# A Mamba scan's last three states taken by channel chunk, with the row broadcasts and two waits reordered

**Profiler page.** The page is one execution under the profiler, slowest core; times in us unless marked ns, Lnnn a source line. Parts: engine busy times, 40 slices in busy tenths (PEclk is TensorE's granted clock), DMA queues, the critical chain, the costliest instruction groups (busy, mean ns, idle before and its releaser), DMA issues. The chain is left out here.

```text
span 371.1 us, 6059 instructions; the slowest of 8 cores (365.7 to 371.1 us)
## 1 busy us (share of the span) xinstructions
PE 302.3 (81%) x2433; PEld 173.6 (47%) x2433; DVE 205.0 (55%) x321; ACT 119.2 (32%) x258; POOL 88.6 (24%) x71
## 2 busy tenths in 40 slices
PE   1899997956975868787789899999989849779993
PEld 1764475632432523343367444444544414747562
DVE  5999965899998879999958221112211211110113
ACT  1101153799885656775303210000010000000012
POOL 1000022016699995666602000000000000000000
PEclk9999998955999989999999899999999987998998
DMA  7999601999995080300007999999999999999970
GB/s 185 294 328 230 129 2 45 306 319 340 349 340 213 0 256 2 127 0 0 2 0 224 301 364 317 343 335 341 347 343 348 339 345 333 333 325 343 344 250 24
DMA packets 12180, 86.89 MB, mean 234 GB/s; under 512 B 1596, under 2 KB 2348, under 8 KB 3640
## 3 DMA queue, kind: packets, MB, share of 16 engines
q1 hardware_dynamic: 11996, 86.39, 71.4%
q10 hardware_dynamic: 156, 0.11, 0.1%
HBM read 86.27 MB, written 0.22 MB: 233 GB/s over the span
## 5 line engine op out<-in xcount | busy, mean ns | idle before, releaser
L600 PE MATMUL psum<-flow,ident 128*128 128x432 f32 x128 | 57.8, 577 | 16.1 <-POOL flow L843 15.6
L843 POOL TENSOR_TENSOR flow<-flow,c_row 128x864 f32<-128x864 f32 x31 | 62.4, 2017 | 31.8 <-DVE flow L965 31.3
L965 DVE TENSOR_TENSOR_SCAN flow<-decay,psum 128x864 f32<-128x864 f32 x32 | 62.5, 1953 | 1.1
L1387 DVE TENSOR_TENSOR share<-psum,owner 128x288 f32<-128x288 f32 x16 | 7.3, 457 | 77.6 <-PE psum L1290 77.6
L1341 ACT ACTIVATE ys<-psum 128x192 f32<-128x192 f32 x16 | 5.3, 330 | 139.6 <-PE psum L1282 139.6
L763 ACT ACTIVATE decay<-dt,a_neg 128x280 f32<-128x280 f32 x96 | 43.5, 518 | 16.7 <-DVE flow L965 12.0
L600 PEld LDWEIGHTS psum<-flow,ident 128*128 128x128 f32 x128 | 23.4, 201 | 37.2 <-POOL flow L843 22.1
L951 DVE TENSOR_TENSOR psum<-dtu,psum 128x864 f32<-128x864 f32 x32 | 34.0, 1062 | 6.9 <-PE psum L580 4.3
L1236 PE MATMUL psum<-early_slots,xs 128*16 128x384 f32 x252 | 32.7, 506 | 0.6 <-PEq L1042 0.6
L1369 DVE COPY rows<-psum 128x384 f32<-128x384 f32 x16 | 8.9, 558 | 40.5 <-PE psum L1236 40.5
L1282 PE MATMUL psum<-early_slots,rows 128*32 128x192 f32 x504 | 27.5, 345 | 3.9 <-DMA early_slots<-in_experts 3.9
(11 more groups left out here) (218 smaller groups left out, 397.1 us busy)
## 6 DMA issues: line engine op xcount, KB each, us to landing
early_slots<-in_experts SPq DMA_DIRECT2D x42, 1152.0 KB, 30.0
late_slots<-in_experts SPq DMA_DIRECT2D x12, 1152.0 KB, 22.1
middle_slot<-in_experts SPq DMA_DIRECT2D x6, 1152.0 KB, 29.6
early_slots<-in_x_rest SPq DMA_DIRECT2D x3, 1512.0 KB, 19.7
w_slot<-in_experts SPq DMA_DIRECT2D x2, 1152.0 KB, 36.1
late_slots<-in_experts SPq DMA_DIRECT2D x2, 768.0 KB, 34.9
early_slots<-in_x_rest SPq DMA_DIRECT2D x2, 756.0 KB, 19.7
pack<-in_pack SPq DMA_DIRECT2D x1, 1201.5 KB
```

The lines of the kernel that those rows point to most:

```text
L600: last = nc.tensor.matmul(bank(mem, Y_BANK[d] + a, HALF), mem.ident, half(mem.flow[u % FLOWS], a), start=n == 0, stop=n == NS - 1)
L843: nc.gpsimd.tensor_tensor(chunks(mem.flow[u % FLOWS]), chunks(mem.flow[u % FLOWS]), mem.c_row[u % C_ROWS].unsqueeze(1).broadcast_to([128, ...
L965: nc.vector.tensor_tensor_scan(tile[:, order], mem.decay[u % DECAYS][:, order], in_psum()[:, order], 0.0, ALU.mult, ALU.add).then_inc(scan ...
```

**Timings so far.**

| what | value |
|---|---|
| time, median of 3 runs | 373.76 us (372.8 to 375.52) |
| profiled execution, its own time | 372.91 us |
| span of the profiled core (slowest of 8) | 371.1 us |
| spans of the eight cores | 365.7 to 371.1 us |
| TensorE busy | 302.3 us (81%) |
| VectorE busy | 205.0 us (55%) |
| ScalarE busy | 119.2 us (32%) |
| GpSimd busy | 88.6 us (24%) |
| VectorE scans (line 965) | 32, 62.5 us, mean 1953 ns |
| VectorE products with the B row (line 951) | 32, 34.0 us, mean 1062 ns |
| GpSimd products with the C row (line 843) | 31, 62.4 us, mean 2017 ns |

**Reference program.**

```python
def step(hst, inp):
    u_t, dt_t, B_t, C_t = inp
    dA = jnp.exp(dt_t[:, :, None] * A)
    hst = hst * dA + (dt_t * u_t)[:, :, None] * B_t[:, None, :]
    y = jnp.einsum('bdn,bn->bd', hst, C_t)
    return (hst, y)
...
y = jnp.swapaxes(ys, 0, 1) + u * D
y = y * jax.nn.silu(z)
return y @ out_w.T
```

**Modification.** Units 29 to 31 no longer stand for one state and three channel chunks each, but for one channel chunk and the last three states (13, 14, 15 of direction two). Their three C rows are spread and copied three units ahead, in turn with the ordinary ones, into the SBUF of the fourth `flow` buffer, and from unit 24 on the ring of `flow` has three buffers. Their three B rows are spread at once into the two adjacent PSUM banks that held the B row and the C row, after all C rows have been copied. A chunk's `y` is complete after its unit, so there are three gates instead of two: the first ahead of the last scan, the second behind it. The last C product is shared by GpSimd (one state) and VectorE (two). All 16 output products of direction one and the residual are placed within units 18 to 29 (four units have two), and those of direction two follow chunk by chunk. In every unit `state_in` waits for the scan before it first and for the B row second; it was the other way round.

```diff
+WHOLE_UNITS = 2 * NS - CH
+ROWS = [*range(27), 29, 27, 30, 28, 31]
+SHORT_RING = 24
+OUTPUT_UNITS = tuple(range(NS + 2, 2 * NS - 2)) + (NS + 4, NS + 7, NS + 10, NS + 12)
...
+        def flow(u):
+            return mem.flow[u % FLOWS if u < SHORT_RING else (u - SHORT_RING) % (FLOWS - 1)]
+        def flow_before(u):
+            return u - FLOWS if u < SHORT_RING + FLOWS - 1 else u - FLOWS + 1
+        def row_at(u):
+            return ROWS.index(u)
+        def last_rows():
+            return mem.psum[:, B_BANK * BANK:B_BANK * BANK + W]
+        def c_row(u):
+            return mem.c_row[u % C_ROWS] if u < WHOLE_UNITS else chunk(mem.last_c, u - WHOLE_UNITS)
...
                 def spread_c(u):
                     d, n = divmod(u, NS)
-                    if u >= 1:
-                        pe.wait_ge(c_kept, u)
+                    if row_at(u) >= 1:
+                        pe.wait_ge(row_kept, row_at(u))
                     nc.tensor.matmul(bank(mem, C_BANK, T), mem.pick[:, NS + n:NS + n + 1].broadcast_to([SPLIT, 128]), mem.split[d],
-                                     start=True, stop=True).then_inc(c_made, 1)
+                                     start=True, stop=True).then_inc(row_made, 1)
+                def spread_last_b():
+                    pe.wait_ge(in_made, WHOLE_UNITS)
+                    pe.wait_ge(row_kept, len(ROWS))
+                    for k in range(CH):
+                        col = WHOLE_UNITS - NS + k
+                        for a in range(2):
+                            low, high = max(k * T, a * BANK), min((k + 1) * T, (a + 1) * BANK)
+                            if low < high:
+                                last = nc.tensor.matmul(last_rows()[:, low:high], mem.pick[:, col:col + 1].broadcast_to([SPLIT, 128]),
+                                                        mem.split[1][:, low - k * T:high - k * T], start=True, stop=True, skip_group_check=True)
+                    last.then_inc(b_made, 1)
...
                 def add_y(u):
                     d, n = divmod(u, NS)
-                    if u < UNITS - 1:
-                        pe.wait_ge(z_made, u + 1)
+                    pe.wait_ge(z_made, u + 1)
                     for a in range(2):
-                        if u == UNITS - 1:
-                            pe.wait_ge(last_z_made, CH - 1 + a)
-                        last = nc.tensor.matmul(bank(mem, Y_BANK[d] + a, HALF), mem.ident, half(mem.flow[u % FLOWS], a), start=n == 0, stop=n == NS - 1)
+                        last = nc.tensor.matmul(bank(mem, Y_BANK[d] + a, HALF), mem.ident, half(flow(u), a), start=n == 0, stop=n == NS - 1,
+                                                skip_group_check=True)
                         if n == NS - 1:
                             last.then_inc(y_whole, 1)
                     if n < NS - 1:
                         last.then_inc(y_added, 1)
+                def add_chunk(u):
+                    c = u - WHOLE_UNITS
+                    if u < UNITS - 1:
+                        pe.wait_ge(z_made, u + 1)
+                    else:
+                        pe.wait_ge(gated, 2 + c)
+                    for k in range(CH):
+                        if u == UNITS - 1:
+                            if k == 0:
+                                pe.wait_ge(third_z_made, 1)
+                            else:
+                                pe.wait_ge(last_z_made, k)
+                        for a in range(2):
+                            low, high = max(c * T, a * HALF), min((c + 1) * T, (a + 1) * HALF)
+                            if low < high:
+                                at = k * T - c * T
+                                last = nc.tensor.matmul(bank(mem, Y_BANK[1] + a, high - low, 128, low - a * HALF), mem.ident,
+                                                        flow(u)[:, at + low:at + high], start=False, stop=c == a + 1 and k == CH - 1, skip_group_check=True)
+                    last.then_inc(y_whole, 1)
...
-                    pe.wait_ge(gated, 2 * d + (1 if c == 0 else 2))
+                    pe.wait_ge(gated, 3 + c if d == 1 else 1 if c == 0 else 2)
...
+                outputs = 0
+                for u in range(UNITS - 1):
+                    if u + 1 < WHOLE_UNITS:
                         spread_b(u + 1)
+                    if WHOLE_UNITS - 3 <= u < WHOLE_UNITS:
+                        spread_c(u + 3)
+                    if u + 1 < WHOLE_UNITS:
                         spread_c(u + 1)
+                    if u == WHOLE_UNITS - 1:
+                        spread_last_b()
                     for k in PE_LAZY.get(u, ()):
                         project_lazy(k)
                     if u == 1:
@@ -652,24 +713,29 @@
                     if u == NS + 1:
                         pe.wait_ge(lazy_freed, len(LAZY))
-                    if u > 0:
+                    if u > WHOLE_UNITS:
+                        add_chunk(u - 1)
+                    elif u > 0:
                         add_y(u - 1)
                     if u in SKIP_UNITS:
                         add_skip(*SKIP_UNITS[u])
-                    if NS + 1 < u < UNITS - 1:
-                        first_output(u - NS - 2)
-                add_y(UNITS - 1)
-                for k in range(NS - 3, (1 + CH) * NBLK):
-                    first_output(k)
-                for i in range(NBLK):
+                    for _ in range(OUTPUT_UNITS.count(u)):
+                        first_output(outputs)
+                        outputs += 1
+                assert outputs == (1 + CH) * NBLK
+                for i in range(2):
                     out_product(1, 0, i)
-                for i in range(NBLK):
-                    for c in range(1, CH):
+                add_chunk(UNITS - 2)
+                for i in range(2, NBLK):
+                    out_product(1, 0, i)
+                add_chunk(UNITS - 1)
+                for c in range(1, CH):
+                    for i in range(NBLK):
                         step = out_product(1, c, i)
-                    if i % 2 == 1:
-                        step.then_inc(out_made, 1)
+                        if c == CH - 1 and i % 2 == 1:
+                            step.then_inc(out_made, 1)
...
-                    for c in range(CH):
-                        at = (d * CH + c) * NS + n
-                        last = nc.scalar.activation(images(chunk(mem.decay[u % DECAYS], c))[:, :, live], images(chunk(mem.dt[d], c))[:, :, live],
+                    for k in range(CH):
+                        c, state = (k, n) if u < WHOLE_UNITS else (u - WHOLE_UNITS, WHOLE_UNITS - NS + k)
+                        at = (d * CH + c) * NS + state
+                        last = nc.scalar.activation(images(chunk(mem.decay[u % DECAYS], k))[:, :, live], images(chunk(mem.dt[d], c))[:, :, live],
                                                     ACT.Exp, scale=mem.a_neg[:, at:at + 1])
                     last.then_inc(decayed, 1)
                 def keep_c(u):
-                    act.wait_ge(c_made, u + 1)
-                    if u >= C_ROWS:
+                    act.wait_ge(row_made, row_at(u) + 1)
+                    if u >= WHOLE_UNITS:
+                        act.wait_ge(y_added, SHORT_RING - 1)
+                    elif u >= C_ROWS:
                         act.wait_ge(z_made, u - C_ROWS + 1)
-                    nc.scalar.activation(mem.c_row[u % C_ROWS], bank(mem, C_BANK, T), ACT.Copy).then_inc(c_kept, 1)
+                    nc.scalar.activation(c_row(u), bank(mem, C_BANK, T), ACT.Copy).then_inc(row_kept, 1)
...
-                    keep_c(u)
+                    if u < WHOLE_UNITS:
+                        keep_c(u)
+                    if WHOLE_UNITS - 3 <= u < WHOLE_UNITS:
+                        keep_c(u + 3)
...
-                    pool.wait_ge(c_kept, u + 1)
-                    nc.gpsimd.tensor_tensor(chunks(mem.flow[u % FLOWS]), chunks(mem.flow[u % FLOWS]),
-                                            mem.c_row[u % C_ROWS].unsqueeze(1).broadcast_to([128, CH, T]), ALU.mult).then_inc(z_made, 1)
+                    if u < WHOLE_UNITS:
+                        pool.wait_ge(row_kept, row_at(u) + 1)
+                        nc.gpsimd.tensor_tensor(chunks(flow(u)), chunks(flow(u)),
+                                                mem.c_row[u % C_ROWS].unsqueeze(1).broadcast_to([128, CH, T]), ALU.mult).then_inc(z_made, 1)
+                    else:
+                        pool.wait_ge(row_kept, len(ROWS))
+                        nc.gpsimd.tensor_tensor(flow(u), flow(u), mem.last_c, ALU.mult).then_inc(z_made, 1)
...
+                pool.wait_ge(scanned, UNITS)
+                tile = chunk(flow(UNITS - 1), 0)
+                nc.gpsimd.tensor_tensor(tile, tile, chunk(mem.last_c, 0), ALU.mult).then_inc(third_z_made, 1)
...
                     d, n = divmod(u, NS)
                     if n == 0:
                         ve.wait_ge((dtu0_ready, dtu1_ready)[d], 1)
-                    ve.wait_ge(b_made, u + 1)
```

(69 more changed lines are left out.)

**Predicted.** VectorE, alternating product and scan at 3.15 us per state, was taken to set the pace. Savings of 2.2 us (waits) and 1.25 us (tail), less 0.2 us for hand-overs, made 3.25 us: 370.5 us, range 368.6 to 374.0.

**Outcome.** Run time went down by 0.53%.

| | before | after |
|---|---|---|
| median time, first measurement (10 runs each) | 374.0 us | 372.2 us |
| ratio, 95% interval | 1 | 0.9947 (0.9923 to 0.9972) |
| ratio in a second measurement, one of the experiments below | 1 | 0.9917 (0.9889 to 0.9946) |
| profiled execution, time and span | 372.91, 371.1 us | 371.92, 370.1 us |

The kernel became 0.5% faster, 2.0 us (0.0053 x 374.0), with an interval of 1.0 to 2.9 us; the second measurement gave 0.8%, 3.1 us.

What follows compares the result with a forecast made beforehand.

Steps and rivals of the forecast that it cites:

- a microsecond saved here is a microsecond of the end: Mixer's end starts the remaining expert loads at 195.16 us, DMA share then 1.00, so savings reach the end whole.
- First term, the order of the waits: VectorE's product after each scan: gap of 0.10 us becomes 0.04, 31 products save about 0.07 us each, 2.2 us.
- Second term, the tail: Behind the last sums: fewer output matmuls gain 2.35 us, less 0.5 (gate) and 0.6 (longer way to last sum): 1.25 us.
- hand-overs between engines: Allowance for passing work from one engine to another: 0.2 us taken off the gain.
- The strongest rival: Last three states: B rows wait for all C rows, stall 2 us or more, no short gap, about 376 us; no separate chance.

Runs made afterwards that it cites:

- second measurement: Both kernels run once more with no edit, the changed kernel against the kernel before: ratio 0.9917 (0.9889 to 0.9946).

**Why the prediction was right, and which terms were mis-sized.**

**Direction and size.** Forecast was 370.5 us, 3.25 us less than before, by a shorter wait ahead of each VectorE product and a shorter tail of the mixer. Measured were 2.0 us less (ratio 0.9947, 0.9923 to 0.9972) and, in a second measurement, 3.1 us less (0.9917, 0.9889 to 0.9946); 3.25 us lies above what the first allows (1.0 to 2.9 us) and within what the second does (2.0 to 4.1 us). The main cause of the gain is that the first load of expert weights behind the mixer goes out earlier, about 3 us after correction for where the first scan starts: from the first scan to that load it was 112.4 us (102.0 + 10.4) before and 109.1 us (100.8 + 8.3) after, in a second pair of traces 111.7 and 109.3 us. On cores that are alike in both kernels, the quickest ones, it was 111.55 us (101.18 + 10.37) and 108.52 us (100.22 + 8.30): 3.0 us, of which 1.8 are the tail and 1.2 the order of the waits.

**Step "a microsecond saved here is a microsecond of the end".** Right to within about half a microsecond. When ten scans of the changed kernel left out a third of their columns, and when VectorE was given further work instead, the first load lay 8.7 us apart (186.6 and 195.3 us, means over the cores) and the end 8.6 us (361.8 and 370.4 us). But the stage behind it is run by the loads, and its length, as a mean over the cores, was 174.5 to 175.2 us in seven traces and 177.0 us in one, the first trace of the changed kernel. In that trace nearly all of the gain was hidden, and with it went a lower rate of the loads in that execution (from 200 to 350 us 332.0 GB/s as a mean over the cores, 336.0 in the kernel before and 335.5 when the changed kernel was traced again), whose cause stays open. Among the seven, those with the new layout had 175.0 to 175.2 us and those with the old one 174.5 to 174.8, so about half a microsecond of the gain may be lost there each time; whether it is, and how, no run shows. The Trainium skill, page HBM Reference, section Specifications (TRN2), gives about 358 GB/s as the effective share of one core. The traces, with 330 to 339 GB/s from 200 to 350 us, lie 5 to 8% under it. At their DMA share of 0.99 to 1.00 in that window there was next to no idle time of the DMA engines in which a late start could be made good.

**First term, the order of the waits: mechanism right, size wrong.** The forecast gave 31 products 0.07 us each, 2.2 us. The gap did fall from 0.10 to 0.04 us, also in a kernel in which nothing but the order was changed, and it returned to 0.11 us when the order alone was put back. The wait that now comes last had been met long before: in the kernel before the B row was complete at 182.03 us, 1.66 us ahead of the product that reads it (183.69 us).

```profile
181.75 0.28 PE L580 MATMUL psum<-split,pick 96*128 96x288 bf16 x1 [0.27 <-DVE psum L951]
```

But from the first to the last scan the kernel with the order alone saved only 1.2 us on the quickest cores (0.8 to 1.5 us as a mean). These rows are the first, the eighteenth and the last scan, in the kernel before and then with the order alone:

```profile
82.86 1.95 DVE L965 TENSOR_TENSOR_SCAN flow<-decay,psum 128x864 f32<-128x864 f32 x1
...
139.27 1.95 DVE L965 TENSOR_TENSOR_SCAN flow<-decay,psum 128x864 f32<-128x864 f32 x1
...
184.03 1.95 DVE L965 TENSOR_TENSOR_SCAN flow<-decay,psum 128x864 f32<-128x864 f32 x1
```

```profile
81.92 1.95 DVE L965 TENSOR_TENSOR_SCAN flow<-decay,psum 128x864 f32<-128x864 f32 x1
...
137.99 1.95 DVE L965 TENSOR_TENSOR_SCAN flow<-decay,psum 128x864 f32<-128x864 f32 x1
...
181.90 1.95 DVE L965 TENSOR_TENSOR_SCAN flow<-decay,psum 128x864 f32<-128x864 f32 x1
```

Up to the eighteenth scan it is 56.41 and 56.07 us: 17 products saved 0.34 us, where the forecast gave them 1.2. From there to the last it is 44.76 and 43.91 us: 14 products saved 0.85 us, 0.07 us for each of the 12 that follow a scan directly. The other two follow a gate of direction one, and their period is 3.45 us in both.

In the middle of direction one GpSimd, not VectorE, sets the pace: it makes the C products and besides these it makes further operations that prepare direction two, six of them of 2.0 to 2.4 us. The timelines of GpSimd alone, first of the kernel before, then of the changed one:

```profile
103.53 2.01 POOL L843 TENSOR_TENSOR flow<-flow,c_row 128x864 f32<-128x864 f32 x1 [0.38 <-POOL xd L865]
...
117.63 2.38 POOL L878 TENSOR_SCALAR gate<-dtu 128x864 f32<-128x864 f32 x1
...
121.94 2.02 POOL L881 TENSOR_TENSOR dt<-dt,gate 128x864 f32<-128x864 f32 x1
...
135.91 4.00 POOL L843 TENSOR_TENSOR flow<-flow,c_row 128x864 f32<-128x864 f32 x2
```

```profile
104.11 2.01 POOL L916 TENSOR_TENSOR flow<-flow,c_row 128x864 f32<-128x864 f32 x1 [0.31 <-POOL xd L941]
...
118.20 2.38 POOL L954 TENSOR_SCALAR gate<-dtu 128x864 f32<-128x864 f32 x1
...
122.51 2.02 POOL L957 TENSOR_TENSOR dt<-dt,gate 128x864 f32<-128x864 f32 x1
...
136.49 4.01 POOL L916 TENSOR_TENSOR flow<-flow,c_row 128x864 f32<-128x864 f32 x2
```

GpSimd works through this stretch without a pause in both, and it lasts 36.4 us in both (103.53 to 139.91, 104.11 to 140.50). Counted from the first scan (82.52 and 83.52 us on these cores) it begins 0.4 us earlier after the change, by what six products had saved, and ends 0.4 us earlier too. Whatever VectorE saves inside, it waits out again. It shows as a wait for the B row, which TensorE sends late because its queue stands at a sum that waits for GpSimd. Windows and timeline of the changed kernel there:

```profile
107.00:139.00 32.00, 23.16 (x70) 11.14 (x69) 27.70 (x20) 20.60 (x46) 31.84 (x21) 0.95 0.52 179
```

```profile
118.29 2.51 PE L632 MATMUL psum<-flow,ident 128*128 128x432 f32 x4 [1.98 <-POOL flow L916]
...
120.60 1.65 PE L664 MATMUL psum<-u,ident 128*128 128x432 f32 x2
...
122.04 0.45 PE L603 MATMUL psum<-split,pick 96*128 96x288 bf16 x1
...
122.59 1.06 DVE L1034 TENSOR_TENSOR psum<-dtu,psum 128x864 f32<-128x864 f32 x1 [3.20 <-PE psum L603]
```

GpSimd is busy 31.84 of 32 us, and one product waits 3.20 us; in the kernel before the wait at this place was 2.85 us on a core that also waited only once in this stretch. Part of the delay is TensorE's own: its granted clock was 0.66 from 118 to 123 us, and four such sums took 2.51 us there and 1.72 us at the end of the mixer. It does not change the outcome: a core in the second trace of the changed kernel had its waits at other products and reached its eighteenth scan 56.06 us after the first, this one after 56.07. About 11 of the 31 products lie in this stretch and two behind gates; 18 x 0.07 us is 1.3 us, close to the 1.2 us measured. The forecast took a period from the end of direction two and multiplied it by all states; the busy digits of GpSimd on the page before (66999956666, with 9 for the slices from 102 to 139 us) showed that the middle is another stage.

**Second term, the tail: underestimated.** Forecast was 1.25 us: 2.35 us for fewer output products, less 0.5 for the gate ahead of the last scan, less 0.6 for a longer way to the last sum. Measured were 1.8 us: the stretch from the last scan to the load fell by 2.07 us (10.37 to 8.30), and the gate delayed the last scan by only 0.25 us. The output products behind the last sums took 2.28 us less (5.04 to 2.76), as forecast. From the end of the last scan to the last sum it was 2.84 us (185.68 to 186.80 + 1.72), against 2.64 before, so this cost 0.2 and not 0.6 us: the last sums began at 186.80 us, while VectorE still made the last C products (186.66 + 0.82), of which GpSimd had made one. The forecast also took off 0.2 us for hand-overs between engines. No row shows them: from the end of the last sum to the load it was 5.78 us before and 3.52 us after, 2.26 us less, so all but 0.02 us of what the output products gave.

**The strongest rival**, a stall of 2 us or more at the last three states because their B rows wait for all C rows in an in-order queue, did not come: the B rows were in place 0.67 us before they were read (175.56 and 176.23 us), and the periods there were the usual 3.08 us.

**What to carry to other kernels.**

Where an engine's next instruction waits for its own last one and for another engine, and the other engine has mostly finished long before, put the engine's own wait first and the other one last; it is free and shortened the period by 0.07 us each time here, but count only the instructions of those stages in which this engine sets the pace. Where a stage ends by releasing a saturated stream of loads, measure a change by the moment at which the first load goes out, counted from a mark ahead of the change: the whole time has a scatter as large as such a gain. An output that is complete by channel chunk can be gated and multiplied while the last scan runs, and the tail shrinks by the products that are moved ahead: here by 2.3 us, of which 0.5 us went to the gate ahead of the last scan and the longer way to the last sum.

**What the runs showed of the hardware.**

- The same two waits in another order changed VectorE's gap after a scan from 0.10 to 0.04 us, although the other wait had been met 1.66 us before. The mechanism is not shown by these runs. The Trainium skill, page Perfetto Trace Analysis, section DVE / Act Engine Instruction, says that a recorded duration ends when the write is acknowledged and that the spread of the semaphore update comes after it. The 0.03 to 0.04 us that are left behind a scan which is waited for agree with it. Section Identifying Dependency Chains of the page says that an instruction with several waits may get separate semaphore instructions ahead of it; that could be where the order enters, but no row here shows these instructions.
- A short VectorE operation between two long ones cost less than its recorded duration: the 128x288 gate of 0.45 us lengthened its period by 0.25 us, and two statistics recorded with 0.61 us lengthened it by 0.39 us.
- The same loads, 54.7 MB per core, took 174.5 to 177.0 us as a mean over the cores that were counted, and 172.6 to 178.1 us on single ones, with the DMA engines at a share of 0.99 to 1.00 from 200 to 350 us (0.92 to 0.94 from the first load to the end).
